# Values by projection per tile, in place of mixing the inputs and projecting the mix, and another split of the rotary products

### Which function is being tuned?

```python
for i in range(6):
    x = attn_layer(shift_tokens(x), Wqkv[i], q_scale[i], k_scale[i], Wo[i]) + x
    x = ffn_layer(shift_tokens(x), ln_g[i], ln_b[i], W1[i], b1[i], W2[i], b2[i]) + x
out = x_in + s * silu(x)

def attn_layer(x, Wqkv, qs, ksc, Wo):          # 16 heads of 64, windows of 32
    q, k, v = split(x @ Wqkv)                  # 128 -> 3 * 1024
    q, k = l2norm(q) * qs, l2norm(k) * ksc
    q = q * cos * scale + rotate_half(q) * sin * scale
    k = k * cos * inv + rotate_half(k) * sin * inv
    # each window of 32 queries sees its own 32 keys and the 32 before
    attn = softmax(where(mask, -big, q @ k.T * 8))
    return (attn @ v) @ Wo

def ffn_layer(x, g, bln, W1, b1, W2, b2):
    a, gate = split(layernorm(x, g, bln) @ W1 + b1)   # 128 -> 2 * 341
    return a * gelu(gate) @ W2 + b2
```

### What was edited?

V is now projected for each tile: the weights staged, split in high and low parts and kept in SBUF grow from 2048 to 3072 columns per layer, `values_in` projects two halves of 512 columns in three fp32r matmuls each, ScalarE copies them to `v_sb`, and DMA copies them to `v2` by window. `values` then multiplies v with the transposed probabilities in fp32, 64 matmuls of 64x64 weights and 32 columns for each tile. The matmuls of `mix`, the transposes of the input rows, the four copies of the mix out of PSUM and the two VectorE passes that made the low part of the probabilities are gone. The turned product of q's second half moves to VectorE, from PSUM, with the copy for it gone; that of k stays on GpSimd. The wait of each tile's banks and the order of all five lists are new; `DRAIN` grows because the lists count their steps from other slots.

```diff
-WVO = HD + PAIRS * C
-WVO_PIECES, WF_PIECES = 8, 4
+WO = PAIRS * C
+WQKV = 3 * HD
+WCOLS = WQKV // 4
+WO_PIECES, WF_PIECES = 4, 4
...
-        wst = sb("wst", [P, 2, 512])
-        w_hi, w_lo = sb("w_hi", [P, 2, 2 * HD], F32R), sb("w_lo", [P, 2, 2 * HD], F32R)
-        wvo_sb = sb("wvo_sb", [P, 2, HD + PAIRS * C])
+        wst = sb("wst", [P, 2, WCOLS])
+        w_hi, w_lo = sb("w_hi", [P, 2, WQKV], F32R), sb("w_lo", [P, 2, WQKV], F32R)
+        wo_sb = sb("wo_sb", [P, 2, WO])
...
-        rows, x2 = sb("rows", [P, 2, 2, C], F32R), sb("x2", [P, WPT, 2, C], F32R)
-        pT_hi, pT_lo = sb("pT_hi", [P, PAIRS, P], F32R), sb("pT_lo", [P, PAIRS, P], F32R)
-        mixed, values_sb = sb("mixed", [P, 2, PAIRS, P]), sb("values_sb", [P, PAIRS, P])
+        v_sb, v2 = sb("v_sb", [P, 2, HD]), sb("v2", [P, WPT, PAIRS, D])
+        pT, values_sb = sb("pT", [P, PAIRS, P]), sb("values_sb", [P, PAIRS, P])
...
+            def duplicate_values(n, r):
+
+                if not valid(n):
+                    return
+                sp.wait_ge(v_ready.sem, v_ready.of(n, r + 1))
+                if n:
+                    sp.wait_ge(valued.sem, valued.of(n - 1, 2))
                 else:
                     sp.wait_ge(s_zero, 1)
-                to, this, last = x2[:].bitcast(F32), rows[:, n % 2].bitcast(F32), rows[:, (n - 1) % 2].bitcast(F32)
-                for half in (0, D):
-                    if n % NT:
-                        sp.dma_start(to[half:half + W, 0], last[P - W:P]).then_inc(s_x2, 16)
-                    sp.dma_start(to[half + W:half + 2 * W, 0], this[0:W]).then_inc(s_x2, 16)
-                    for w in range(1, WPT):
-                        sp.dma_start(to[half:half + 2 * W, w], this[W * (w - 1):W * (w + 1)]).then_inc(s_x2, 16)
+                to, cols = D * r, slice(512 * r, 512 * r + 512)
+                this, last = v_sb[:, n % 2, cols], v_sb[:, (n - 1) % 2, cols]
+                done = s_v2[r]
+                if n % NT:
+                    sp.dma_start(flat(v2[to:to + W, 0]), last[P - W:P]).then_inc(done, 16)
+                sp.dma_start(flat(v2[to + W:to + 2 * W, 0]), this[0:W]).then_inc(done, 16)
+                for w in range(1, WPT):
+                    if w != 2 * r + 1:
+                        sp.dma_start(flat(v2[to:to + 2 * W, w]), this[W * (w - 1):W * (w + 1)]).then_inc(done, 16)
...
+            def turn(n):
+                if not valid(n):
+                    return
+
+                pool.wait_ge(raw_ready.sem, raw_ready.of(n, 1))
                 pool.wait_ge(rot_ready.sem, rot_ready.of(n, 1))
                 if n:
-                    pool.wait_ge(joined.sem, joined.of(n - 1, g + 1))
-                turned_product(nc.gpsimd, n, g, 512, raw[:, g, :]).then_inc(turned.sem, 1)
+                    pool.wait_ge(joined.sem, joined.of(n - 1, RAW + 1))
+                turned_product(nc.gpsimd, n, RAW, 512, raw[:]).then_inc(turned.sem, 1)
...
             for s in SLOTS:
-                turn(s + 3, 1)
-                next_weights_low(s + 3)
-                join(s + 3, 1)
-                normalise(s + 3)
-                probabilities(s + 2)
-                turn(s + 4, 0)
-                next_rotary(s + 3)
-                deviations(s + 1)
-                join(s + 4, 0)
+                turn(s - 3)
+                join(s - 3, 1)
+                normalise(s - 3)
+                deviations(s - 5)
+                next_rotary(s + 1)
+                next_weights_low(s - 3)
+                probabilities(s - 4)
+                join(s - 2, 0)
...
+            def copy_out(n):
+                if not valid(n):
+                    return
+
+                act.wait_ge(projected.sem, projected.of(n, 2 * RAW + 2))
+                if n:
+                    act.wait_ge(turned.sem, turned.of(n - 1, 1))
+                nc.scalar.activation(raw[:], pj[1][:], ACT.Copy).then_inc(raw_ready.sem, 1)
...
-            def probabilities_high(n, j):
+            def probabilities_out(n, j):
                 if not valid(n):
                     return
                 job = ("PT", n, j)
                 if n:
 
-                    act.wait_ge(ring_filled, filled(("MIX", n - 1, 3)))
-                evacuate(job, pT_hi[:, 4 * j:4 * j + 4, :], quad(job), p_hi_ready)
-
-            def rows_out(n):
-                if not valid(n):
-                    return
-                job = ("ROWS", n, 0)
+                    act.wait_ge(valued.sem, valued.of(n - 1, j + 1))
+                evacuate(job, pT[:, 4 * j:4 * j + 4, :], quad(job), pT_ready)
+
+            def values_copy(n, j):
+                if not valid(n):
+                    return
+                job = ("V", n, j)
                 if n >= 2:
 
-                    act.wait_ge(s_x2, 16 * rows_dmas(n - 1))
-                evacuate(job, rows[:, n % 2], bank_of(job)[:, 0:2 * P].rearrange("p (a b) -> p a b", a=2), rows_ready)
-
-            def mixed_out(n, j):
-                if not valid(n):
-                    return
-                job, c = ("MIX", n, j), 2 * W * (j // 2)
-                if n:
-
-                    act.wait_ge(ring_filled, filled(("U", n - 1, 1)))
-                evacuate(job, mixed[:, j % 2, :, c:c + 2 * W].rearrange("p c (k q) -> p k c q", k=2),
-                         bank_of(job)[:].rearrange("p (k c q) -> p k c q", k=2, c=PAIRS), mixed_ready)
+                    act.wait_ge(s_v2[j], 16 * v2_dmas(n - 1))
+                    act.wait_ge(valued.sem, valued.of(n - 2, 2))
+                evacuate(job, v_sb[:, n % 2, 512 * j:512 * j + 512], bank_of(job)[:], v_ready)
...
-                copy_out(s + 2, 1)
-                mixed_out(s, 0)
-                mixed_out(s, 1)
-                mixed_out(s, 2)
-                mixed_out(s, 3)
-                gelu(s - 1, 0)
-                causal_pT(s + 2)
-                gelu(s - 1, 1)
-                gelu(s - 1, 2)
-                values_out(s, 0)
-                warm_exp(s)
-                values_out(s, 1)
-                rows_out(s + 1)
-                input_high(s + 3)
-                exponentials(s + 1)
-                causal_qkv(s + 4)
-                queries(s + 2, 0)
-                queries(s + 2, 1)
-                square(s + 3, 0)
-                square(s + 3, 1)
-                copy_out(s + 3, 0)
-                keys(s + 2, 0)
-                keys(s + 2, 1)
-                square(s + 3, 2)
-                centred_squares(s)
-                causal_exp(s + 3)
-                probabilities_high(s + 1, 0)
-                probabilities_high(s + 1, 1)
-                causal_mixed(s + 2)
-                square(s + 3, 3)
-                next_weights_high(s + 3)
+                gelu(s - 3, 1)
+                gelu(s - 3, 2)
+                probabilities_out(s - 2, 0)
+                probabilities_out(s - 2, 1)
+                next_weights_high(s)
+                values_out(s - 2, 0)
+                values_copy(s - 1, 1)
+                causal_mixed(s - 3)
+                input_high(s + 1)
+                values_out(s - 2, 1)
+                exponentials(s - 1)
+                square(s + 1, 0)
+                queries(s, 0)
+                centred_squares(s - 2)
+                square(s + 1, 1)
+                causal_qkv(s + 3)
+                queries(s, 1)
+                causal_pT(s - 1)
+                values_copy(s, 0)
+                warm_exp(s - 2)
+                keys(s, 0)
+                keys(s, 1)
+                square(s + 1, 2)
+                square(s + 1, 3)
+                causal_exp(s + 1)
+                copy_out(s + 1)
+                gelu(s - 2, 0)
...
+                if c == 2 * RAW + 1:
+                    dve.wait_ge(raw_ready.sem, raw_ready.of(n, 1))
+                else:
                     dve.wait_ge(squared.sem, squared.of(n, c + 1))
-                else:
-                    dve.wait_ge(raw_ready.sem, raw_ready.of(n, g + 1))
                 tab = rot[:, n // NT % 2, :, n % NT, g, :]
                 bank, heads = pj[c % 2], H // 2
                 last = nc.vector.tensor_tensor(t1[:, n % 2, g, h:h + 512].rearrange("p (h d) -> p h d", h=heads),
                                                bank[:].rearrange("p (h d) -> p h d", h=heads),
                                                tab[:, 0].unsqueeze(1).to_broadcast([P, heads, D]), ALU.mult)
-                if c % 2 == 0:
-                    last = turned_product(nc.vector, n, g, 0, bank[:])
+                if c != 2 * RAW + 1:
+                    last = turned_product(nc.vector, n, g, h, bank[:])
                 last.then_inc(roped.sem, 1)
...
-            def probabilities_low(n, j):
-                if not valid(n):
-                    return
-
-                dve.wait_ge(p_hi_ready.sem, p_hi_ready.of(n, j + 1))
-                c = slice(4 * j, 4 * j + 4)
-                nc.vector.tensor_tensor(pT_lo[:, c, :], bank_of(("PT", n, j))[:].rearrange("p (a b) -> p a b", a=4),
```

(218 more changed lines are left out.)

154 lines of the change are left out of this document (64 added, 90 removed).

### What does the profiler show before the change?

The page is one execution under the profiler, slowest core; times in us unless marked ns, Lnnn a source line. Parts: engine busy times, 40 slices in busy tenths (PEclk is TensorE's granted clock), DMA queues, the critical chain, the costliest instruction groups (busy, mean ns, idle before and its releaser), DMA issues.

```text
span 491.3 us, 16669 instructions; the slowest of 8 cores (484.4 to 491.3 us)
## 1 busy us (share of the span) xinstructions
PE 445.1 (91%) x6454; PEld 371.3 (76%) x6454; DVE 408.5 (83%) x859; ACT 382.1 (78%) x728; POOL 325.5 (66%) x228
## 2 busy tenths in 40 slices
PE   3446999999999999999999999999999999999773
PEld 3234778888788888888878877888888888888663
DVE  2487799999999999999999999899999888875433
ACT  2334678889888889888988987988898798888544
POOL 4667876886886786687688678669767756750100
PEclk9997799999999999999999999999999999999986
DMA  7540212523131341132232123132112310110100
GB/s 136 141 127 13 62 39 76 125 62 82 43 85 51 94 110 40 31 104 61 73 100 60 33 77 109 29 87 58 49 59 72 80 35 17 45 29 22 40 1 21
DMA packets 35212, 31.74 MB, mean 65 GB/s; under 512 B 5952, under 2 KB 34624, under 8 KB 35136
## 3 DMA queue, kind: packets, MB, share of 16 engines
q1 hardware_dynamic: 35136, 30.69, 23.9%
HBM read 18.21 MB, written 0.26 MB: 38 GB/s over the span
## 4 chain that ended last, share of the span: by engine, by line
PE 70%; DVE 17%; issue 4%; ACT 4%; DMA 2%; POOL 1%; SPq 1%; DVEq 0%; ACTq 0%; POOLq 0%
PE ring L1095 28%; PE pj L1095 16%; PE sc L1095 11%; PE ring L1131 8%; DVE norm_v L826 7%; PE ring L1182 4%; DVE mx L862 3%; DVE norm_v L836 3%; DMA wst<-wqk_dram 2%; PE ring L1261 1%; PE ring L1192 1%; DVE ring L928 1%; DVE norm_p L783 1%; SPq L369 1%; ACT mixed L567 1%
## 5 line engine op out<-in xcount | busy, mean ns | idle before, releaser
L472 POOL TENSOR_TENSOR t<-t 128x1024 f32<-128x1024 f32 x48 | 113.8, 2371 | 48.1 <-DVE t L812 48.0
L553 ACT ACTIVATE sq<-pj 128x512 f32<-128x512 f32 x96 | 57.4, 598 | 34.1 <-PE pj L1095 32.0
L812 DVE TENSOR_TENSOR t<-pj,rot 128x512 f32<-128x512 f32 x96 | 66.1, 688 | 14.1 <-ACT sq L553 8.4
L491 POOL TENSOR_TENSOR t<-t,norm_r 128x1024 f32<-128x1024 f32 x24 | 45.7, 1905 | 46.0 <-DVE norm_r L792 40.9
L317 POOL TENSOR_TENSOR t<-raw,rot 128x512 f32<-128x512 f32 x48 | 61.6, 1284 | 7.0 <-ACT raw L562 7.0
L567 ACT ACTIVATE mixed<-ring 128x512 f32<-128x512 f32 x96 | 49.6, 603 | 18.1 <-PE ring L1095 18.1
L1095 PE MATMUL pj<-w_hi,xs_hi 128*128 128x512 f32 x96 | 46.7, 487 | 12.7 <-DVE xs_lo L966 11.7
L826 DVE TENSOR_REDUCE norm_v<-sq 128x32 f32<-128x2048 f32 x24 | 54.6, 2276 | 0.7 <-ACT sq L553 0.6
L1131 PE MATMUL ring<-eye,t 128*128 128x128 f32 x384 | 53.1, 284 | 1.9 <-POOL t L472 1.3
L1095 PE MATMUL ring<-mixed,wvo_sb 128*64 128x128 f32 x768 | 52.5, 279 | 1.6 <-ACT mixed L567 1.0
L501 POOL TENSOR_TENSOR pn<-e,den 128x1024 f32<-128x1024 f32 x24 | 45.7, 1906 | 11.9 <-DVE den L893 11.9
(11 more groups left out here) (124 smaller groups left out, 1057.8 us busy)
## 6 DMA issues: line engine op xcount, KB each, us to landing
x<-rows SPq DMA_DIRECT2D x144, 64.0 KB, 2.0
wst<-wqk_dram SPq DMA_DIRECT2D x48, 128.0 KB, 2.9
wvo_sb<-wvo_dram SPq DMA_DIRECT2D x48, 128.0 KB, 3.4
x<-rows SPq DMA_DIRECT2D x84, 32.0 KB, 1.8
wf_sb<-wf_dram SPq DMA_DIRECT2D x18, 134.5 KB, 3.2
wf_sb<-wf_dram SPq DMA_DIRECT2D x6, 134.0 KB, 3.2
qsc_sb<-qsc_dram SPq DMA_DIRECT2D x6, 128.0 KB, 5.4
tab_sb<-tabs_dram SPq DMA_DIRECT2D x1, 512.0 KB, 7.4
```

The costliest lines, as they stand in the source:

```text
L472: nc.gpsimd.tensor_tensor(v, v, t2[:, g, :], ALU.add).then_inc(joined.sem, 1)
L491: nc.gpsimd.tensor_tensor(v, v, norm_r[:, n % NORMS, H:2 * H].unsqueeze(2).to_broadcast([P, H, D]), ALU.mult).then_inc(normed.sem, 1)
L553: nc.scalar.activation(sq[:, c // 2, h:h + 512], pj[c % 2][:], ACT.Square).then_inc(squared.sem, 1)
L812: last = nc.vector.tensor_tensor(t1[:, n % 2, g, h:h + 512].rearrange("p (h d) -> p h d", h=heads), bank[:].rearrange("p (h d) -> p h d", ...
```

### How fast was the old version?

| quantity | before |
| --- | --- |
| median of 3 runs, slowest core | 491.81 us (491.55 to 493.85) |
| the profiled execution | 493.12 us |
| its span, slowest core | 491.3 us |
| granted TensorE clock, mean of that core | 0.976 |
| busy share PE / DVE / ACT / POOL | 91% / 83% / 78% / 66% |
| chain that ended last, by engine | PE 70%, DVE 17%, issue 4%, ACT 4%, DMA 2% |

### Faster or slower?

Slower: a run takes 5.9% more time than it did.

The changed kernel takes 521.41 us (519.79 to 522.99, 4 runs) against 492.1 us (491.55 to 493.85, 4 runs): a ratio of 1.0589, 95% interval 1.0546 to 1.0632. It is 29.3 us slower. The profiled execution took 519.79 us, its longest span is 517.9 us. In the kernel with the halves not in turn and in the one with two banks, further down, some cores had a lower granted clock for a part of the time, so for these two the steps that ran at full clock are compared, not the times.

The account below looks back on a forecast made before the run. TensorE was taken to bound the kernel. Per tile, 4.0 us removed less 3.4 added gave about 0.5 us, 12 us over 24 tiles; with 2 us gained from the order, 479 us was forecast, range 466 to 500.

Parts of the forecast that it names:

- That TensorE bounds the kernel: Steady part, where the change acts: TensorE busy 19.74 of 20 us, VectorE close behind at 18.86; a tile's period about 17.8 us.
- What is removed: TensorE, per tile: the mix 1.66 us, its projection twice about 1.05, two row transposes some 0.2; together about 4.0 us less.
- The projection of v: TensorE, per tile: two added projections of 512 columns at 0.69 us each, 1.4 us more.
- The small matmuls: TensorE, per tile: 64 added fp32 value matmuls, 128 instructions at 16 ns, estimated from the scores' 12 ns; 2.0 us more.
- The way to the other side: Small value matmuls not overlapping in pairs: 27 ns each, 3.5 us, a tile 1 us longer, about 512 us; slower given 0.22.
- VectorE: Per tile: two passes of 680 ns lost, one similar gained; 0.7 us less, from about 16.8 to 16.1, just under TensorE's 17.2.
- The ends: Start and end of the run: two hand-overs fall away, against more weight to load and split; about nothing.
- The order: New order of the work on TensorE: may close small gaps or open some; given 2 us of gain.

### Why was the prediction wrong?

I forecast 479 us, 466 to 500, and faster with a chance of 0.70; the kernel takes 521.4 us against 492.1 before. The main cause is the price of the 64 small fp32 matmuls a tile, which multiply v by the probabilities: they take 3.97 us of TensorE, 31 ns for each of the 128 instructions, where I had put 2.0 us. With the weight columns of these matmuls halved, and with them the partitions that they write, the kernel took 483.2 us, 4 us from my forecast. (That kernel leaves out half of each head's values; it shows the price, and is no way to save it.)

- **That TensorE bounds the kernel** was right. It was busy 19.74 of 20 us before and 20.00 after, and between 100 and 420 us it waited 0.2 us for another engine. What TensorE lost became the kernel's time: a step went from 17.43 to 18.65 us, and the 23 steps grew by 27.4 us, where the whole span grew by 26.6. The step of before that I had worked out by counting, 17.8 us, was a little high.
- **What is removed**, about 4.0 us a tile for the mix, its projection and the row transposes, was right (4.12 by the starts).
- **The projection of v**, put at 0.69 us a half, was somewhat low: 0.86 us. My price was the distance between two projections in a row; the new ones stand between other groups, where a first matmul of this shape takes up 0.31 us in place of 0.23 and the hand-over behind costs some more. That is 0.3 us a tile.
- **The small matmuls**, put at 16 ns an instruction from the scores' 12, is the step that failed. I had called the differences "half the columns and twice the weights" and weighed them lightly. The scores have 32 weight columns and use eight parts of the array, the new ones have 64 and use two. The traces show the rule: with 64 weight columns each part starts an instruction once in 58 ns, with 32 once in 31 to 32 ns, and the parts work side by side. So two parts give 29.2 ns an instruction, two parts with half the weight columns 15.6, four parts in rotation with all 64 columns 15. With eight instructions on one part and then eight on the other, the runs overlap and 32.5 ns results, again with 58 ns between the starts in a part. Doubling the 32 moving columns changed next to nothing (523.0 us), and separate PSUM banks with two parts left the price at 29 ns, so the streaming and the bank don't set it. With weights and moving operand exchanged, the shape of the scores, it was 12 ns; there the rule for the parts alone would give 4, so something else sets the pace, which no run here shows. Weight columns are also the partitions that a matmul writes; the runs can't tell the load of the weights from anything else that goes by their number.
- **The way to the other side** was named: 27 ns each, 3.5 us, 512 us. Measured were 29.2 ns, and 31 with the hand-overs, and 521 us. The price was nearly right and its reason was not, so the match is in part luck: I spoke of pairs that don't overlap, and the traces show them starting together, one pair in 58 ns. I gave it too little weight, and my range ended at 500 us, short of the 512, although I had given a slower kernel a chance of 0.22. The shape had no row in the trace of before, and its nearest relative differed by two and by four in just the two things that turned out to count.
- **VectorE** was expected to be close behind at 16.1 us a tile; it has 14.8 (253.82 us of 320, times 18.65). I had started from 16.8, out of a stretch of 20 us; over 100 to 420 us it was 16.1 already before the change (294.90 us of 320, times 17.43). The two passes less and one more took off the 0.7 that I had said, and 0.6 us came unlooked for, see below. It played no part: with q's turned product back on GpSimd the kernel took 523.9 us and the step stayed at 18.65 us.
- **The ends**, "about nothing", were right as a sum: 2.8 us less before the first mark, 2.0 us more behind the last.
- **The order**, 2 us of gain, gave rather more, if all of it is the order's: the groups that both kernels have took 0.35 us less a step, 8 us over 23 steps. Of this 0.2 us is one transpose, which takes 0.02 us to the next start behind it in place of 0.25 now that a projection follows it. No run changed the order alone.

The Trainium skill bears on the failed step. "TensorE: Matmul & The Clock Gate", section "LDWEIGHTS (loading the stationary operand)", has the time of a weight load go by its columns and not by its rows, columns / 1.2 in ns; worked out from it, as an estimate, that is 53 ns for 64 and 27 for 32. The intervals between the starts in one part, 58 and 31 to 32 ns, lie 5 ns above and differ from each other as the formula has it, by some 27 ns; the run of eight on one part agrees too. "TensorEngine Tiling (Array Packing)", section "Key Properties", says that different tiles can load weights and multiply in parallel; that four parts in rotation halved the cost of the same work agrees.

### What carries over to other kernels?

A small matmul is priced by its own shape: count the weight columns and how many parts of the array the sequence rotates over, not only the columns streamed. Here 64 columns on two parts cost 29 ns an instruction, 32 columns 15.6, four parts 15, and the exchanged operands 12. So, where the layout allows it, the outputs may go to more parts in turn, or the narrower operand in as weights. A cheaper matmul is not yet a faster kernel: the kernels with four parts and with the operands exchanged took 535.0 and 521.4 us; with two banks and later copies they made TensorE wait 1.7 us a step. And when the largest new term has no row of its own in the profile, a small change of its price is worth the whole forecast: 15 ns more an instruction was 46 us over 24 tiles, and the range should have held it.

### What did the runs show that I had not expected?

- Twice the streamed columns were free: 32 or 64 moving columns, 0.47 us for 16 instructions in both, 521.4 and 523.0 us.
- Taking the two row halves in turn gained only 10% over taking them in runs of eight (29.2 against 32.5 ns), while four parts in turn gained half (15 ns). TensorE had begun the run on the other part 0.26 us into a run of 0.47, so most of the overlap was kept.
- The small VectorE step behind the sum of squares took 816 ns before and 170 after, where other work stands between the two. Before, it came straight behind the reduce that it reads; in the new order the gated values, the maxima and a rotary product stand between them. Rows of the groups between 100 and 420 us, before and then after (busy us, mean ns, idle before):

```profile
L836 DVE TENSOR_SCALAR norm_v<-norm_v 128x32 f32<-128x32 f32 x18 | 14.7, 816 | 0.6
```

```profile
L833 DVE TENSOR_SCALAR norm_v<-norm_v 128x32 f32<-128x32 f32 x17 | 2.9, 170 | 0.0
```

That is 0.65 us of VectorE a step, and no time of the kernel, since VectorE waits for TensorE anyway. No run was made on it alone, so that the distance is the cause isn't shown.
